# Last stage of a two-layer decoder: the rows of the maximum are put into place by ScalarE's queue and not by SyncE's

**Profile.** One profiled execution on the slowest core, in us unless ns is written; L12 is line 12 of the kernel. 1 busy time (PEld: TensorE's weight loads), 2 busy tenths in 40 slices (PEclk: granted clock), 3 DMA queues, 4 the chain that ended last, 5 costly groups with the idle time before them and its releaser, 6 DMA issues.

```text
span 1392.9 us, 20408 instructions
## 1 busy us (share of the span) xinstructions
PE 1158.8 (83%) x7136; PEld 748.5 (54%) x7136; DVE 817.0 (59%) x1724; ACT 593.2 (43%) x1123; POOL 267.3 (19%) x245
## 2 busy tenths in 40 slices
PE   3789898876989999995748779887998879988886
PEld 2355555543868888884423435353555436543355
DVE  2745545434567777775438746775665756666622
ACT  2232423222365555552412456544643546445630
POOL 3300000002445555532500022001300013000000
PEclk9899999975999999997867999999899999998998
DMA  9010100002111111101261233322232133223000
GB/s 311 2 48 1 48 1 1 1 0 69 46 46 46 46 46 46 39 27 62 71 104 51 36 87 85 89 37 54 83 55 82 37 65 87 43 82 51 15 8 8
DMA packets 63787, 73.71 MB, mean 53 GB/s; under 512 B 12265, under 2 KB 50346, under 8 KB 63682
## 3 DMA queue, kind: packets, MB, share of 16 engines
q1 hardware_dynamic: 60962, 68.09, 19.1%
q10 hardware_dynamic: 2720, 4.26, 0.9%
HBM read 59.69 MB, written 12.46 MB: 52 GB/s over the span
## 4 chain that ended last, share of the span: by engine, by line
PE 20%; DVE 12%; issue 12%; DMA 3%; SPq 3%; ACT 1%; POOL 1%; DVEq 0%; POOLq 0%; ACTq 0%
DVE chunk_max L1960 7%; PE c_bank L2234 3%; PE c_bank L2220 3%; PE c_bank L2045 3%; PE c_bank L2196 3%; PE c_bank L2128 2%; PE c_bank L2140 2%; PE c_bank L2178 1%; SPq L1563 1%; DMA q_stack<-max_row 1%; DMA q_parts<-q_part 1%; DVE c_den L1987 1%; PE c_bank L2151 1%; SPq L1580 1%; DMA c_ctxT<-in_ctxT 1%
## 5 line engine op out<-in xcount | busy, mean ns | idle before, releaser
L1790 ACT ACTIVATE probs<-c_bank 128x512 f32<-128x512 f32 x384 | 224.3, 599 | 298.4 <-PE c_bank L2220 295.5
L1960 DVE TENSOR_REDUCE chunk_max<-c_bank 128x1 f32<-128x512 f32 (+1 forms) x512 | 264.2, 567 | 148.3 <-PE c_bank L2196 146.6
L2196 PE MATMUL c_bank<-k_stack,q_stack 96*128 96x512 bf16 (+1 forms) x512 | 173.7, 366 | 43.4 <-DVE chunk_max L1960 23.0
L2220 PE MATMUL c_bank<-q_stack,k_stack 99*128 99x256 bf16 (+1 forms) x832 | 161.1, 285 | 33.3 <-DMA q_stack<-max_row 21.8
L2220 PEld LDWEIGHTS c_bank<-q_stack,k_stack 99*128 99x128 bf16 (+1 forms) x832 | 74.3, 102 | 122.0 <-issue 39.5
L2234 PE MATMUL c_bank<-probs,c_v 128*32 128x256 f32 (+1 forms) x1664 | 119.8, 404 | 3.2 <-ACT c_den L1779 1.8
L2196 PEld LDWEIGHTS c_bank<-k_stack,q_stack 96*128 96x128 bf16 x512 | 52.1, 103 | 116.0 <-DVE chunk_max L1960 76.2
L998 PE MATMUL b_bank<-lnT_hi,w_hi 128*128 128x512 f32 x256 | 105.0, 410 | 7.4 <-DVE h_full L1232 6.7
L999 PE MATMUL b_bank<-lnT_lo,w_hi 128*128 128x512 f32 x256 | 102.8, 402 | 0.0
L1000 PE MATMUL b_bank<-lnT_hi,w_lo 128*128 128x512 f32 x256 | 102.7, 401 | 0.0
L1049 POOL TENSOR_TENSOR h_lo<-h_full,h_hi 128x512 fp32r<-128x512 f32 x64 | 85.8, 1341 | 68.3 <-ACT h_hi L1096 68.3
(11 more groups left out here) (277 smaller groups left out, 2159.8 us busy)
## 6 DMA issues: line engine op xcount, KB each, us to landing
k_stack<-k_parts SPq DMA_DIRECT2D x96, 128.0 KB, 4.3
k_parts<-k_part SPq DMA_DIRECT2D x24, 384.0 KB, 3.0
c_ctxT<-in_ctxT SPq DMA_DIRECT2D x5, 1601.0 KB, 6.8
k_stack<-k_parts SPq DMA_DIRECT2D x96, 72.1 KB, 2.6
landing<-in_gateT SPq DMA_DIRECT2D x8, 512.0 KB, 3.8
landing<-in_upT SPq DMA_DIRECT2D x8, 512.0 KB, 4.7
landing<-in_downT SPq DMA_DIRECT2D x8, 512.0 KB, 5.7
a_ctxT<-in_ctxT SPq DMA_DIRECT2D x2, 1601.0 KB, 9.8
```

Of the source, the lines that this page charges most:

```text
L1790: act.activation(probs[:, (g * PAIRS + b) % 2, t % 4].rearrange("p t s -> p (t s)"), score_bank(g, t)[:], ACT.Exp).then_inc(prob_ready.sem, 1)
L1960: dve.tensor_reduce(chunk_max[:, u % (2 * GROUP), c:c + 1], bank[MAX_BANKS[n % 3]][:, 0:width(c)], AX.X, ALU.max).then_inc(max_read.sem, 1)
L2196: pe.matmul(bank[MAX_BANKS[n % 3]][:, 0:width(c)], q_stack[0:STACK, g * GROUP + h, j * P:(j + 1) * P], k_stack[0:STACK, g % 2, h, c * CHUN ...
L2220: last = pe.matmul(score_bank(g, t)[0:m, e * SEQ:(e + 1) * SEQ], k_stack[0:DEEP, g % 2, h, tile * P:tile * P + m], q_stack[0:DEEP, g * GRO ...
```

**Starting point.**

| what | before |
|---|---|
| time, median of three runs | 1394.37 us (1389.08 to 1396.70) |
| the profiled execution: time, span | 1394.74 us, 1392.9 us |
| granted TensorE clock over the span | 0.925 |
| PE busy | 1158.8 us (83%) |
| VectorE busy | 817.0 us (59%) |
| ScalarE busy | 593.2 us (43%) |
| last stage with attention, 743 to 1350 us: PE busy | 437.90 + 84.11 us |
| time that the scores' matmuls waited for the rows of the maximum (PE, L2220) | 21.8 us, 7 times |

**Reference program.**

```python
def _L1_xattn_ref(query, key_value, Wq, bq, Wk, bk, Wv, bv, Wo, bo):
    Q = query @ Wq.T + bq                 # 256 tokens, 16 heads of 16
    K = key_value @ Wk.T + bk             # 1601 tokens
    V = key_value @ Wv.T + bv
    ...
    scores = jnp.einsum('bhsd,bhtd->bhst', Q, K) * scale
    attn = jax.nn.softmax(scores, axis=-1)
    ctx = jnp.einsum('bhst,bhtd->bhsd', attn, V)
    ...
    return ctx @ Wo.T + bo

x = x + _L1_attn_ref(_layernorm(x), ...)
x = x + _L1_xattn_ref(_layernorm(x), ctx_2048, ...)
x = x + _L1_ffn_ref(_layernorm(x), ...)
```

**Patch.** The three transfers of a group's maximum rows leave SyncE's program and go into ScalarE's, behind its exponential of step 23. ScalarE waits for `max_row` there and issues the transfers on its own queue. Their number, size, source, destination and semaphore stay as they are. For the first group of the first batch they stand at the end of ScalarE's preparation.

```diff
@@ sync
-                def stack_max(i, g):
-                    sp.wait_ge(*max_row_ready(i, g + 1))
-                    for n in range(PARTS):
-                        sp.dma_start(q_stack[STACK + n:STACK + n + 1, g * GROUP:(g + 1) * GROUP, :],
-                                     max_row[n * GROUP:(n + 1) * GROUP, :]).then_inc(max_stacked.sem, 16)
@@ sync, ahead
                     load_ctx(i + 1)
-                    stack_max(i, 0)
@@ sync, body
                             stack_k(ni, ng, 0)
-                        if g + 1 < GROUPS or more:
-                            stack_max(*following(i, g))
                         if g + 2 < GROUPS or more:
                             sp.wait_ge(*score_psum(i, (g + 1) * STEPS))
                             stack_k(ni, ng, 1)
@@ scalar
+                def stack_max(i, g):
+
+                    act.wait_ge(*max_row_ready(i, g + 1))
+                    for n in range(PARTS):
+                        act.dma_start(q_stack[STACK + n:STACK + n + 1, g * GROUP:(g + 1) * GROUP, :],
+                                      max_row[n * GROUP:(n + 1) * GROUP, :]).then_inc(max_stacked.sem, 16)
@@ scalar, body
                             if t == 4 and not (first and g == 0):
                                 copy_den(*preceding(i, g))
+                            if t == ROWS_STEP + 1 and (g < GROUPS - 1 or more):
+                                stack_max(*following(i, g))
                             if s == 4 and not first:
                                 copy_v(i, 3, 4)
@@ scalar, ahead
                     copy_v(i, 3, 4)
+                    stack_max(i, 0)
```

**Forecast.** TensorE was taken to bound the last stage, waiting for the maximum rows' transfers where the change acts. Gains of 13.5 and 9 us less a 7 us loss made about 15 us: 1380 us predicted, range 1369 to 1391.

**Outcome.** Run time went up by 0.6%.

The changed kernel takes 1406.61 us (median of 20 runs, 1399.76 to 1412.95) against 1397.64 us for the kernel before (20 runs, 1387.81 to 1407.47): ratio 1.006, 95% interval 1.0036 to 1.0084. It is slower by a little over half a per cent. The profiled executions differ by 6.3 us: span 1399.2 us against 1392.9, granted clock 0.921 against 0.925.

What follows compares the result with a forecast made beforehand.

Steps and rivals of the forecast that it cites:

- SyncE was late at the end of group 1: End of group 1, three of four batches: rows ready at 964.07 us, SyncE issues at 968.36, TensorE stands still 5.91 us.
- about 4.5 us of the 5.91 goes, in each of three batches, 13.5 us: End of group 1: issues 2.75 us earlier and transfers some 2 us faster shorten TensorE's gap, 13.5 us in all.
- land some 2 us faster: End of group 1: maximum rows, no longer behind the key transfers in SyncE's queue, land some 2 us faster.
- 3 us a batch, 9 us in all: Behind the group 1 gap: part of the half-speed clock stretch goes, as the remaining gap is short; 9 us gained.
- I count 1.2 us each, 7 us: About six ends, three of group 0 and three in the last batch: later issues lose 1.2 us each, 7 us.
- the ends of group 2: Among the ends outside the six counted as losing: other matmuls cover the later issue, so no loss was counted.
- The way to the other side: Last stage: transfers land no sooner than issued earlier, clock falls, fifteen ends lose 1.3 us each: 1405 us; slower given 0.07.

**Why the prediction was wrong.**

The prediction was 1380 us, range 1369 to 1391, faster by about 15; the kernel got slower by 0.6%, to 1406.61 us. **The main cause of the outcome:** at the ends of groups where SyncE had issued the maximum rows 0.03 us after they were ready, ScalarE issues them 0.47 to 1.25 us after, and at the end of group 1 in the last batch they landed 0.95 us more slowly. At seven ends TensorE waits 0.4 to 2.1 us longer for them, and group 1, behind the longest of these waits, runs at a lower granted clock. ScalarE doing only these ends, with SyncE left in place at the end of group 1, measured a ratio of 1.0079 (1.0039 to 1.0118), alone as large as the whole loss. The gain at the end of group 1 that should have paid for it went into a new wait: ScalarE doing only that end measured 0.9949 (0.9916 to 0.9982).

- **Right: SyncE was late at the end of group 1.** It came 4.29 us after the rows were ready, as it was still occupied with the next batch's queries, and ScalarE issued them 0.86 us after. TensorE's wait for the rows fell from 5.91 to 1.87 us.
- **Wrong, the biggest step: "about 4.5 us of the 5.91 goes, in each of three batches, 13.5 us".** 2.1, 0.7 and 0.8 us went, 3.6 in all (2.4 and 5.1 in two other traces with ScalarE at this place). SyncE's late order held the keys of the group after the next as well, and the max pass that runs beside the scores needs them: TensorE started its scores at 974.54 us and then waited 3.33 us for keys. The kernel before, whose keys were issued as late, hid this wait behind the longer one. With SyncE's keys issued ahead of the queries the wait for keys was gone, the wait for rows was 0.94 us, and the kernel measured 0.9935 (0.9896 to 0.9974), so the order in SyncE's program was a cost there and not only the engine that issued the rows. SyncE issuing the rows itself in the new order was not tried.
- **Wrong: "land some 2 us faster".** From the start of the third issue to TensorE's restart it took 4.4 us before (969.66 to 974.08) and 3.9 after (970.69 to 974.54, the start being 970.08 and half of the 1.22 us that the last two issues took). Another engine's queue left behind the place in SyncE's row but not the traffic. The Trainium skill, "DMA: Bandwidth & Descriptors", section "Issuing engines are not separate DMA queues", says that transfers from all issuing engines run on the same 16 engines and interleave. The traces agree: with ScalarE issuing the rows and twelve key transfers of SyncE's, issued from 970.03 us on, under way beside them, this took 3.9 us; where nothing moved beside, rows from ScalarE landed in 1.62 us.
- **Mis-sized: "3 us a batch, 9 us in all" from the clock.** It came back in part. In group 2 the granted clock went from 0.89 to 0.93 in two batches, and those stretches shrank by 2.5 and 2.6 us, waits included; less the waits that is about 1.8 us each. In the first batch it went from 0.96 to 0.92, and the stretch shrank by 0.7 us though its wait was 2.1 shorter. It fell to 0.50 as before: the remaining gap was not short, as the two waits in sum, 5.2 us, are nearly the old one. With SyncE's keys ahead of the queries, where the wait for keys was gone and the one for rows was 0.94 us, the clock stayed at 1.00 and group 2 took 39.2 us in place of 45.6.
- **Mis-sized: the other ends, "I count 1.2 us each, 7 us".** Their waits cost 9.6 us: 1.5, 2.1 and 2.1 at the ends of group 0; 1.2 and 0.4 at ends of group 3, which had been put down as covered; 0.4, 1.5 and 0.4 in the last batch. (The 0.4 us at the end of group 3, in the second batch, is not ScalarE's lateness: with SyncE issuing there it was 0.5.) The step missed two things. First, SyncE, no longer held by the rows, issues the second half of the keys while they move: at the end of group 1 in the last batch the keys' first issue came 0.62 us behind that of the third row before, and 0.17 us ahead of it after, and the third row took 1.61 us to land before, 2.56 in the changed kernel, and 1.62 when the keys were held until the rows had landed. The section "Queues, rings and completion order" of the same page of the Trainium skill says that each engine takes turns between the queues it has work for, a packet at a time; by that rule a small transfer beside large ones from another queue is slowed, and the three numbers agree with it. Second, the clock: group 1, which starts behind the new 1.7 us gaps, ran at 0.91 and not at 1.00 in the second and third batch and took 2.8 to 2.9 us more, 0.8 of it more than the wait itself; in the first batch it took 4.0 us more at 0.88. With ScalarE at the end of group 1 only, so that these gaps are absent, group 1 of the second and third batch took 38.1 and 38.0 us at 1.00, as before; with the keys first and the gaps left, 42.9 and 44.2 us at 0.88 and 0.85.
- **Right: the ends of group 2.** Other matmuls cover the later rows there; the delay stayed at 5.2 us.
- **The way to the other side** that had been named, 1405 us by 8 us won and 19.5 lost, gave nearly the right time by wrong sizes: by the traces the waits won 3.6 us and lost 9.6, and with what the clock added the last stage came out 9.7 us longer. That the times meet is chance.

Held exponentials were not what cost: where nothing else moved, TensorE lost 0.46 us, as much as the issues were later (0.45 us), though ScalarE's last two exponentials came behind the three issues.

**What to carry to other kernels.**

A long wait hides those that would end just before it. Before an issue is moved from one engine to another, look for what else its old program issues late at that place, here the keys, and find the next consumer behind the wait. Here changing the order in the late program as well took some 17 us off the changed kernel; changing the engine alone had cost 9. And an engine that is late in one place can be on time in all the others: move the issue only where it is late, and ask what the freed engine will now send beside it.

**What the hardware showed that was not expected.**

- ScalarE issues transfers while its own instruction still runs: the exponential began at 1099.46 us and took 0.60, the first issue behind it in the program began at 1099.54. The prediction had let it wait for the exponential's end; at the end of group 1 the first issue came 0.86 us behind the rows and not 1.54. The next exponential did come behind the three issues, which took 1.84 us, and began at 1101.57. The profile names TensorE as what it waited for, but its scores (L2221, 65 rows) were made from 1100.12 to 1100.72.
- Three small transfers, 2 KB each, need 1.6 us from the last one's issue to landing when alone, and 2.6 us beside six larger ones (72 KB each) from the other queue.
- A wait of 1.76 or 1.80 us of TensorE was followed by stretches with a mean granted clock of 0.91 and 0.89, one of 0.41 us at the same place by 1.00. The clock falls in the traces are not at fixed places, so a single trace gives no price for one gap.
